# A four-layer network on eight cores: an early dummy exponential, zero products moved into TensorE's waits, and two casts placed ahead of two weight roundings

## Chip, cores, metric

One Trainium2 chip, all 8 of its cores; every core works on its own 512 tokens (2 sequences of 256) and they exchange nothing. The metric is the device time in microseconds of the slowest core, for one launch of the whole network.

## The reference, cut to what matters

Eight blocks in a row, each `x = layernorm(x + block(x))`: attention, mixture of experts, latent attention, mixture, selective scan, mixture, windowed attention, 4-bit multi-layer perceptron. Two of them are touched.

```python
# L3_attn: each head of 8 numbers sees the token itself and the two before it
scores = stack([einsum('bhtd,bhtd->bht', q, shift(k, j)) * scale for j in range(3)], -1)
att = softmax(where(valid, scores, -inf), -1)
y = sum(att[..., j:j+1] * shift(v, j) for j in range(3))
return y @ Wo.T + bo

# L0_ffn: 8 experts of hidden width 256, two chosen per token
h = gelu(x @ w_in[e]);  out = sum over chosen e of gate[e] * (h @ w_out[e])
```

## The kernel before, in words

The stages are blocks of five programs, one for each engine, written out by hand with semaphores. A block ends when all five engines are through with their own program; only then does the next start, and a fresh block shows as a wait on the line of `nc.Block()`, L258. Work of the next stage that needs no result of this one is slotted in where a program calls `ahead(...)`.

**The first mixture (`f0`)** goes in rounds `k`, two for each of 8 experts (`ht` is 2, so `small` is true). In a round TensorE makes a hidden tile of 128x512 (`hidden(k)`, L968 to L972, three products of split numbers), ScalarE applies GELU in place (L916), then either ScalarE (L927) or VectorE (L1178) rounds the tile to its high part `hh`, VectorE subtracts to get the low part `hl` (L1187), and three rounds later TensorE multiplies both by the second weights (`outward`, L62 to L64). `rounded_by_scalar(k)` names the tiles that ScalarE rounds: in this stage k = 0, 1, 2, 3 and then every fourth from 6. Once for each expert ScalarE also rounds the weights of the expert four further on (`split`, L893, written to `w_h`), of which GpSimd makes the low part (L870). In round 5 (`GT`) ScalarE copies the turned gates (`gst`, L930), VectorE takes their low part (L1134), and TensorE broadcasts the first gate (L1002).

**The last attention (`a3`)** computes queries, keys and values, copied out of the accumulator banks by ScalarE (L2082, L2083, L2086), the three products of query and shifted key (VectorE, GpSimd), the sums over a head by a product with a block matrix (L2103, L2105), and subtracts the largest (L2144 to L2150). ScalarE takes the exponential of each sequence (L2090); before it, its program calls `ahead(act)`, which is the last stage's turning of its weights: TensorE turns them (L2210) and ScalarE copies them (L2203). VectorE then sums the three exponentials (`den`, L2153); TensorE turns the sums, 16 columns at a time (L2116); VectorE inverts and widens them (L2158, L2161); TensorE turns them back (L2122); VectorE sums the weighted values (L2165) and multiplies by the inverses (L2169); TensorE makes the output product (L2129), and VectorE and GpSimd the layer norm (L295 to L304, L124, L105).

**Zero products.** `keep_running(bank, n)` has TensorE multiply `n` tiles of zeros (128x256, bf16, L284) into a bank that nobody reads. `a3` calls it with 14 ahead of the first turning of the sums and with 16 as its last work.

**The last stage (`f3`)** starts with 30 such products, ahead of turning the first quantised input (L2270); VectorE quantises (L162 to L183); TensorE makes gate and up products (L2276), ScalarE the SiLU (L2252), VectorE their product (L2319).

Of the kernel before, what the change touches and what calls it, by code (L numbers as in the profile page):

```python
# [13 lines left out]
ACT = mybir.ActivationFunctionType  # L14
# [172 lines left out]
class Program:  # L187
# [521 lines left out]
    def mixture(self, sb, router, act_fn, n_shared, ht, rms=False, biases=False, latent=False,  # L709
# [7 lines left out]
        NE = n_shared + NR  # L717
# [4 lines left out]
        small = H <= 2 * P  # L722
        RAW, WR = (4, 6) if small else (3, 3)
        EARLY = 4 if small else 2
# [74 lines left out]
        def main():  # L799
# [87 lines left out]
            def scalar(act, ahead):  # L887
                def split(e):
                    if e >= RAW:
                        act.wait_ge(w_loaded[e % RAW], 16 * (e // RAW))  # L890
                    if e >= WR:
                        act.wait_ge(o_ps, (e - WR + 1) * ht)
                    act.activation(w_h[:, e % WR, :], w_in[:, e % RAW, :], ACT.Copy).then_inc(w_high, 1)  # L893

                if router == "mlp":
                    act.wait_ge(hid_ps, 1)
                    act.activation(hid_r[:], ps[bR][0:32, :], ACT.Gelu, bias=bg1[:, 0:1]).then_inc(hid_kept, 1)

                def score():
                    act.wait_ge(shifted, 1)  # L900
                    act.activation(te[:], ta[:], ACT.Sigmoid if router == "sigmoid" else ACT.Exp).then_inc(exp_done, 1)

                def rms_high(g):
                    if g:
                        act.wait_ge(rl_done, g)
                    act.activation(RH[:, g, :], ps[bG][:], ACT.Copy, scale=gains[:, g:g + 1]).then_inc(rh_done, 1)

                if rms:
                    rms_high(0)
                if router != "mlp":  # L910
                    score()
                for k in range(NU):
                    e, j = divmod(k, ht)
                    act.wait_ge(h_ps, k + 1)
                    hidden = ps[bH[k % HP]][:]
                    act.activation(hidden, hidden, act_fn, bias=b1[:, k:k + 1] if biases else 0.0).then_inc(h_act, 1)  # L916
                    if k == 0 and router == "mlp":
                        score()
                    if rms and k == 3:
                        rms_high(1)  # L920
                    if small and j == ht - 1 and e + EARLY < NE:
                        split(e + EARLY)
                    if rounded_by_scalar(k):
                        act.wait_ge(h_act, k + 1)
                        if k >= HR:
                            act.wait_ge(o_ps, k - HR + 1)
                        act.activation(hh[:, k % HR, :], hidden, ACT.Copy).then_inc(h_high_act, 1)  # L927
                    if k == GT:
                        act.wait_ge(gt_ps, 1)
                        act.activation(gst[:], ps[bR][0:2 * GK, :], ACT.Copy).then_inc(gt_high, 1)  # L930
                    for r in range(NR):
                        if gate_at(r) == k:
                            act.wait_ge(gbc_ps, r + 1)
                            if r >= GB:
                                act.wait_ge(o_read, r - GB + 1)
                            act.activation(gsb[:, r % GB, :], ps[bG][:], ACT.Copy).then_inc(gbc_kept, 1)
                    if j == ht - 1 and e + EARLY < NE and not small:
                        split(e + EARLY)
                    ahead(act, pieces(k))
                    if n_shared and k == n_shared * ht + LAG - 1:  # L940
                        if biases:
                            act.wait_ge(bias_ps, 1)
                        else:
                            act.wait_ge(o_ps, n_shared * ht)
                        act.activation(acc[:], ps[bO[0]][:], ACT.Copy).then_inc(acc_done, 1)
                ahead(act, slice(1))
                for s in range(S):
                    if latent:
                        act.wait_ge(tail[s].xt_ps, 1)
                        act.activation(self.XH[:, s * T:(s + 1) * T], act_turn[s][:, 0:T], ACT.Identity, bias=self.latent_ln[:, 1:2],  # L950
                                       scale=self.latent_ln[:, 0:1]).then_inc(tail[s].xh_kept, 1)
                    else:
                        tail[s].act(act)
# [1051 lines left out]
    def window_attention(self, sb):  # L2005
# [40 lines left out]
        def main():  # L2046
            q = both(sb, "q", [P, T])
            prod, e, pv = both(sb, "prod", [P, W, T]), both(sb, "e", [P, W, T]), both(sb, "pv", [P, W, T])
            m, den, o, on = (both(sb, n, [P, T]) for n in ("m", "den", "o", "on"))
            rec, recw = both(sb, "rec", [P, KC, H]), both(sb, "recw", [P, KC, H, DH])  # L2050
            bA, bB, bC, bD = [ps[0], ps[4]], [ps[1], ps[5]], [ps[2], ps[6]], [ps[3], ps[7]]
# [27 lines left out]
            def scalar(act, ahead):  # L2079
                for s in range(S):  # L2080
                    act.wait_ge(qk_ps[s], 1)
                    act.activation(q[s][:], bA[s][:, 0:T], ACT.Identity, bias=vec[:, 0:1])  # L2082
                    act.activation(kp[s][:, W - 1:], bA[s][:, T:2 * T], ACT.Identity, bias=vec[:, 1:2]).then_inc(qk_kept[s], 1)  # L2083
                for s in range(S):
                    act.wait_ge(v_ps[s], 1)
                    act.activation(vp[s][:, W - 1:], bB[s][:, 0:T], ACT.Identity, bias=vec[:, 2:3]).then_inc(v_kept[s], 1)  # L2086
                ahead(act)
                for s in range(S):
                    act.wait_ge(shifted[s], 1)
                    act.activation(e[s][:], e[s][:], ACT.Exp, scale=SCALE).then_inc(exp_done[s], 1)  # L2090

            def tensor(pe, ahead):
                for s in range(S):
                    xh, xl = self.XH[:, s * T:(s + 1) * T], self.XL[:, s * T:(s + 1) * T]
                    mm3(nc, bA[s][:, 0:T], wh[:, 0:D], wl[:, 0:D], xh, xl)
                    mm3(nc, bA[s][:, T:2 * T], wh[:, D:2 * D], wl[:, D:2 * D], xh, xl).then_inc(qk_ps[s], 1)
                for s in range(S):
                    xh, xl = self.XH[:, s * T:(s + 1) * T], self.XL[:, s * T:(s + 1) * T]
                    mm3(nc, bB[s][:, 0:T], wh[:, 2 * D:], wl[:, 2 * D:], xh, xl).then_inc(v_ps[s], 1)
                for s in range(S):  # L2100

                    pe.wait_ge(prod_done[s], 1)
                    nc.tensor.matmul(bC[s][:], heads[:], prod[s][:, 0:2, :].rearrange("p j t -> p (j t)"), start=True, stop=True)  # L2103
                    pe.wait_ge(prod2_done[s], 1)
                    nc.tensor.matmul(bA[s][:, 0:T], heads[:], prod[s][:, 2, :], start=True, stop=True).then_inc(s_ps[s], 1)  # L2105
                ahead(pe)
                for s in range(S):
                    pe.wait_ge(v_kept[s], 1)
                    tail[s].pe_residual()
                    nc.tensor.matmul(tail[s].out_ps, one_row[:], bo[:], start=False, stop=False)  # L2110
                self.keep_running(bD[0], 14)
                for s in range(S):

                    pe.wait_ge(den_done[s], 1)
                    for t in range(KC):
                        mm = nc.tensor.matmul(bD[s][:, t * H:(t + 1) * H], den[s][:, t * P:(t + 1) * P], self.idF[:, 0:P:DH],  # L2116
                                              start=True, stop=True)
                    mm.then_inc(dent_ps[s], 1)
                for s in range(S):
                    pe.wait_ge(rec_done[s], 1)  # L2120
                    for t in range(KC):
                        mm = nc.tensor.matmul(bD[s][:, T + t * P:T + (t + 1) * P],  # L2122
                                              recw[s][:, t, :, :].rearrange("p h d -> p (h d)"), self.idF[:],
                                              start=True, stop=True)
                    mm.then_inc(rec_ps[s], 1)
                for s in range(S):
                    pe.wait_ge(on_done[s], 1)
                    for t in range(KC):
                        mm = nc.tensor.matmul(bB[s][:, T + t * P:T + (t + 1) * P], on[s][:, t * P:(t + 1) * P], wo[:],  # L2129
                                              start=False, stop=(t == KC - 1))  # L2130
                    mm.then_inc(tail[s].y_ps, 1)
                self.keep_running(bC[0], 16)

            def vector(dve, ahead):
                v = nc.vector
# [334 lines left out]
```

## Time and profile before

| | us |
|---|---|
| runs of the kernel before | 484.5, 485.77, 516.84 (median 485.77) |
| the profiled execution's own time | 485.06 |
| its span on the slowest core (core 1) | 483.3 |
| spans of the eight cores | 479.8 to 483.3 |
| TensorE busy | 428.9 (89%) |
| VectorE busy | 386.4 (80%) |
| ScalarE busy | 234.2 (48%) |
| GpSimd busy | 201.9 (42%) |

The span is from the first to the last instruction of one core. The busy share of an engine is a mean over eight stages that have different limits, so the two stages touched have to be read by themselves. A row of the time line gives start, duration, engine, line, operation, what is written and read, count, and in brackets how long the engine had been idle before it and who ended that.

### The profile page before, as it was taken

To read this page: it belongs to the slowest core of one execution; us is meant where nothing else is said; L and a number is where in the kernel's file an instruction comes from. 1 tells how busy PE (TensorE), PEld (TensorE's weight loads), DVE (VectorE), ACT (ScalarE), POOL (GpSimd) and SP (SyncE) were. 2 spreads that over 40 slices of the span, in tenths; PEclk is the share of its full clock that TensorE was granted. 3 is DMA by queue.
4 is the path that set the end of the run, shared out by engine and by line. 5 is a ranking of instruction groups with operands and counts; after the bars stand their busy time and mean duration, and the time that the engine had idled before them with its cause. 6 is when DMAs were issued, how large, how long until landed. Compare 5 with 4: busy or idle time off the path is not lost. (4 is left out here: it accounts for less than half of the span.)

```text
span 483.3 us, 6854 instructions; the slowest of 8 cores (479.8 to 483.3 us)
## 1 busy us (share of the span) xinstructions
PE 428.9 (89%) x2330; PEld 315.1 (65%) x2330; DVE 386.4 (80%) x762; ACT 234.2 (48%) x411; POOL 201.9 (42%) x188
## 2 busy tenths in 40 slices
PE   8979899879999998989999985888878999987994
PEld 6757566758888898867777751222246777765673
DVE  5897497677888856388888779999977988858795
ACT  3350775135345434377776276555515777523120
POOL 2864134244444431523664331777731455422101
PEclk9797999998999999999999997899999999999798
DMA  6740200060000001037230070000002230000000
GB/s 148 213 152 1 88 1 1 5 182 0 1 1 1 1 3 23 0 94 169 87 102 0 1 154 0 0 1 0 1 0 93 83 115 1 0 2 0 2 0 23
DMA packets 10875, 21.15 MB, mean 44 GB/s; under 512 B 3060, under 2 KB 5720, under 8 KB 10776
## 3 DMA queue, kind: packets, MB, share of 16 engines
q1 hardware_dynamic: 10376, 18.72, 13.3%
q0 software_dynamic: 320, 1.84, 1.8%
q8 instruction: 19, 0.31, 0.2%
q14 instruction: 16, 0.13, 0.1%
q10 hardware_dynamic: 144, 0.15, 0.1%
HBM read 20.44 MB, written 0.26 MB: 43 GB/s over the span
## 5 line engine op out<-in xcount | busy, mean ns | idle before, releaser
L1187 DVE TENSOR_TENSOR f_hl<-bank,f_hh 128x512 fp32r<-128x512 f32 x92 | 63.1, 688 | 3.9 <-ACT f_hh L927 1.5
L870 POOL TENSOR_TENSOR f_w_l<-f_w_in,f_w_h 128x1024 fp32r<-128x1024 f32 (+1 forms) x19 | 41.0, 2159 | 48.0 <-ACT f_w_h L893 48.0
L1178 DVE CAST f_hh<-bank 128x512 fp32r<-128x512 f32 x66 | 45.5, 689 | 9.5 <-ACT bank L916 8.3
L284 PE MATMUL bank<-still 128*128 128x256 bf16 x382 | 50.2, 287 | 1.4 <-POOL still L324 1.1
L1814 POOL TENSOR_TENSOR m_hc<-m_h,m_cs 128x512 f32<-128x512 f32 x31 | 39.4, 1270 | 23.8 <-DVE m_h L1983 23.8
L880 POOL TENSOR_TENSOR f_acc<-f_acc,f_tmp 128x512 f32<-128x512 f32 x20 | 25.8, 1289 | 49.5 <-DVE f_tmp L1149 49.5
L1905 PE MATMUL bank<-m_hc,idF 128*128 128x512 f32 x64 | 36.9, 666 | 10.0 <-POOL m_hc L1814 10.0
L284 PEld LDWEIGHTS bank<-still 128*128 128x128 bf16 x382 | 38.5, 103 | 10.5 <-issue 3.3
L62 PE MATMUL bank<-f_hh,f_w_h 128*128 128x512 f32 x92 | 40.5, 440 | 4.7 <-DVE f_hl L1187 4.7
L1389 POOL TENSOR_TENSOR a_up_in<-a_up_in 128x256 f32<-128x256 f32 x32 | 24.0, 762 | 49.4 <-DVE a_up_in L1652 49.3
L916 ACT ACTIVATE bank<-bank 128x512 f32<-128x512 f32 x52 | 30.1, 584 | 22.4 <-PE bank L972 22.4
L1983 DVE TENSOR_TENSOR_SCAN m_h<-bank,m_dbu 128x512 f32<-128x512 f32 x32 | 38.7, 1212 | 0.0
L64 PE MATMUL bank<-f_hl,f_w_h 128*128 128x512 f32 x92 | 36.2, 393 | 0.0
L63 PE MATMUL bank<-f_hh,f_w_l 128*128 128x512 f32 x92 | 36.0, 392 | 0.0
L1853 ACT ACTIVATE bank<-m_delta,m_a 128x510 f32<-128x510 f32 x32 | 22.1, 690 | 25.7 <-DVE m_h L1983 23.6
L916 ACT ACTIVATE bank<-bank,f_b 128x512 f32<-128x512 f32 x40 | 26.2, 660 | 14.8 <-PE bank L972 14.3
L1411 ACT ACTIVATE a_pt<-bank 128x512 f32<-128x512 f32 x32 | 18.7, 594 | 25.8 <-PE bank L1533 25.8
L1548 PE MATMUL bank<-a_va,a_pt 128*128 128x65 f32 x256 | 30.9, 275 | 0.0
L1548 PEld LDWEIGHTS bank<-a_va,a_pt 128*128 128x128 f32 x256 | 29.8, 192 | 0.9
L1905 PEld LDWEIGHTS bank<-m_hc,idF 128*128 128x128 f32 x64 | 10.1, 195 | 30.3 <-POOL m_hc L1814 29.5
L1663 DVE TENSOR_REDUCE a_negm<-bank 128x2 f32<-128x512 f32 x32 | 22.0, 688 | 6.4 <-PE bank L1507 5.9
L62 PEld LDWEIGHTS bank<-f_hh,f_w_h 128*128 128x128 f32 x92 | 17.2, 187 | 14.9 <-DVE f_hl L1187 7.1
(379 smaller groups left out, 1101.5 us busy)
## 6 DMA issues: line engine op xcount, KB each, us to landing
f_w_in<-in_f_w SPq DMA_DIRECT2D x19, 512.0 KB, 5.2
a_up_in<-in_a_up SPq DMA_DIRECT2D x5, 512.0 KB, 8.5
f_w_in<-in_f_w SPq DMA_DIRECT2D x8, 256.0 KB, 4.6
m_sel<-in_m_sel POOLq DMA_DIRECT2D x1, 1024.0 KB, 10.9
f_sel<-in_f_sel POOLq DMA_DIRECT2D x3, 256.0 KB, 9.9
a_fw_in<-in_f_w SPq DMA_DIRECT2D x1, 576.0 KB, 6.4
a_cs<-in_a_cs SPq DMA_DIRECT2D x2, 256.0 KB, 7.7
a_wout<-in_a_wout SPq DMA_DIRECT2D x1, 512.0 KB, 11.2
```

The costliest lines, as they stand in the source:

```text
L62: nc.tensor.matmul(out, wh, xh, start=start, stop=False)
L63: nc.tensor.matmul(out, wl, xh, start=False, stop=False)
L64: return nc.tensor.matmul(out, wh, xl, start=False, stop=stop)
L284: self.nc.tensor.matmul(bank[:, 0:T], self.still[:, 0:P], self.still[:], start=True, stop=True)
L870: pool.tensor_tensor(w_l[:, e % WR, :], w_in[:, e % RAW, :], w_h[:, e % WR, :].bitcast(F32), ALU.subtract).then_inc(w_low, 1)
L916: act.activation(hidden, hidden, act_fn, bias=b1[:, k:k + 1] if biases else 0.0).then_inc(h_act, 1)
L1178: v.tensor_copy(hh[:, k % HR, :], hidden).then_inc(h_high, 1)
L1187: v.tensor_tensor(hl[:, k % HR, :], hidden, hh[:, k % HR, :].bitcast(F32), ALU.subtract).then_inc(h_split, 1)
L1548: m = nc.tensor.matmul(out, pt[:, n % NP, k * T + t * P:k * T + (t + 1) * P], va[:, k, h, :], start=(k == 0), stop=(k == KC - 1))
L1814: pool.tensor_tensor(hc[:, q % RC, :], h[:, q % RH, :], cs[:, n % 2, :], ALU.mult).then_inc(hc_done, 1)
L1905: nc.tensor.matmul(ps[bY[k]][:], self.idF[:], hc[:, q % RC, :], start=False, stop=(n == NST - 1)).then_inc(sum_done, 1)
L1983: v.tensor_tensor_scan(h[:, q % RH, :], dA[q % RA], dbu[:, q % RD, :], 0.0, ALU.mult, ALU.add).then_inc(h_done, 1)
```

## The change

Four edits in `a3` and one in `f0`.

- In `a3`, ScalarE takes an exponential of one column (`self.act_pad`, which nobody reads) right after it has copied the values, ahead of the copies of the last stage's turned weights.
- TensorE gets 10 zero products between turning the sums and turning their inverses back, and 9 between that and the output product.
- The zero products at the end of the stage go from 16 to 10.
- In `f0`, ScalarE's rounding of the weights (`split`) comes behind its rounding of the hidden tile in place of ahead of it. This changes the order in rounds 1 and 3 alone: `split` runs in the odd rounds, and of the odd rounds only 1 and 3 are rounded by ScalarE. The other mixtures have `ht` = 4 and are not `small`.

```diff
@@ mixture, scalar
-                    if small and j == ht - 1 and e + EARLY < NE:
-                        split(e + EARLY)
                     if rounded_by_scalar(k):
                         act.wait_ge(h_act, k + 1)
                         if k >= HR:
                             act.wait_ge(o_ps, k - HR + 1)
                         act.activation(hh[:, k % HR, :], hidden, ACT.Copy).then_inc(h_high_act, 1)
+                    if small and j == ht - 1 and e + EARLY < NE:
+                        split(e + EARLY)
@@ window_attention, scalar
                     act.activation(vp[s][:, W - 1:], bB[s][:, 0:T], ACT.Identity, bias=vec[:, 2:3]).then_inc(v_kept[s], 1)
+                act.activation(self.act_pad[:], self.mhalf[:, 0:1], ACT.Exp)
                 ahead(act)
@@ window_attention, tensor
                     mm.then_inc(dent_ps[s], 1)
+                self.keep_running(bC[0], 10)
                 for s in range(S):
                     pe.wait_ge(rec_done[s], 1)
...
                     mm.then_inc(rec_ps[s], 1)
+                self.keep_running(bC[0], 9)
                 for s in range(S):
                     pe.wait_ge(on_done[s], 1)
...
                     mm.then_inc(tail[s].y_ps, 1)
-                self.keep_running(bC[0], 16)
+                self.keep_running(bC[0], 10)
```

## Rows read from the trace of the kernel before

**Rows 1.** All cores: span and mean granted TensorE clock of each.

```profile
core 1: 483.3 us, clock 0.961
core 7: 482.6 us, clock 0.950
```

**Rows 2.** Time line of ScalarE, core 1, last attention.

```profile
436.93 0.49 ACT L2203 ACTIVATE f_wg<-bank 128x384 f32<-128x384 f32 x1 [3.13 <-PE bank L2210]
...
438.57 1.28 ACT L2090 ACT_TABLE_LOAD   x1
```

**Rows 3.** Time line of VectorE, core 1, last attention into the last stage.

```profile
440.74 1.03 DVE L2153 TENSOR_REDUCE a_den<-a_e 128x256 f32<-128x768 f32 x1 [0.77 <-ACT a_e L2090]
...
448.26 0.49 DVE L295 BATCH_NORM_STATS2 a_stats<-bank 128x6 f32<-128x128 f32 x2 [0.98 <-PE bank L2129]
...
450.94 0.73 DVE L105 TENSOR_SCALAR X<-bank,a_meanvar,a_rstd 128x128 f32<-128x128 f32 x2 [0.16 <-POOL a_rstd L124]
452.80 0.42 DVE L162 TENSOR_REDUCE f_absmax<-X 128x16 f32<-128x256 f32 x1 [1.12 <-PEq L258]
```

**Rows 4.** Time line of TensorE, core 1, the same stage.

```profile
443.39 0.62 PE L2116 MATMUL bank<-idF,a_den 128*128 128x16 f32 x4 [0.94 <-DVE a_den L2153]
444.61 1.16 PE L2122 MATMUL bank<-idF,a_recw 128*128 128x128 f32 x8 [0.60 <-DVE a_recw L2161]
447.01 2.07 PE L2129 MATMUL bank<-a_wo,a_on 128*128 128x128 f32 x8 [1.24 <-DVE a_on L2169]
448.87 3.62 PE L284 MATMUL bank<-still 128*128 128x256 bf16 x16
```

**Rows 5.** Stretches of core 1: busy of five engines, then granted clock.

```profile
444.00:446.00 2.00, 1.17 (x9) 0.97 (x8) 2.00 (x6) 0.00 (x0) 0.00 (x0) 0.98 0.00 0
446.00:448.00 2.00, 0.99 (x4) 1.00 (x5) 1.28 (x3) 0.00 (x0) 0.00 (x0) 0.50 0.01 4
```

**Rows 6.** Stretch and time line of core 0, the end of the stage.

```profile
444.00:450.00 6.00, 4.75 (x28) 3.81 (x26) 4.88 (x20) 0.00 (x0) 1.39 (x2) 0.72 0.00 1
450.51 0.42 DVE L162 TENSOR_REDUCE f_absmax<-X 128x16 f32<-128x256 f32 x1 [0.36 <-PEq L258]
```

**Rows 7.** Time lines of core 1, the last stage's start.

```profile
452.79 3.44 PE L284 MATMUL bank<-still 128*128 128x256 bf16 x30 [0.30 <-PEq L258]
456.33 0.20 PEld L2270 LDWEIGHTS bank<-idF,f_xq 128*128 128x128 f32 x2 [0.39 <-DVE f_xq L183]
460.42 0.53 DVE L2319 TENSOR_TENSOR f_h<-bank,f_silu 128x352 f32<-128x352 f32 x1 [0.31 <-ACT f_silu L2252]
```

**Rows 8.** Two long waits of TensorE, core 1, and stretches behind them.

```profile
34.38 0.67 PE L91 MATMUL bank<-X,idF 128*128 128x256 f32 x2 [2.91 <-DVE a_rope_t L675]
36.40:43.00 6.60, 5.99 (x16) 4.62 (x15) 6.46 (x7) 0.00 (x0) 4.53 (x5) 0.50 0.00 0
284.18 1.13 PE L1871 MATMUL bank<-m_xt,m_xp_w 128*128 128x512 f32 x2 [1.63 <-ACT m_xt L1828]
284.20:288.00 3.80, 3.80 (x22) 2.34 (x22) 3.44 (x3) 2.72 (x4) 2.34 (x1) 1.00 0.99 182
```

**Rows 9.** Time line of ScalarE, core 1, first mixture, rounds 1 to 5.

```profile
57.98 0.58 ACT L916 ACTIVATE bank<-bank 128x512 f32<-128x512 f32 x1
58.48 0.62 ACT L893 ACTIVATE f_w_h<-f_w_in 128x512 fp32r<-128x512 f32 x1
59.00 0.59 ACT L927 ACTIVATE f_hh<-bank 128x512 fp32r<-128x512 f32 x1
59.47 0.60 ACT L916 ACTIVATE bank<-bank 128x512 f32<-128x512 f32 x1
60.10 0.60 ACT L927 ACTIVATE f_hh<-bank 128x512 fp32r<-128x512 f32 x1
...
63.62 0.59 ACT L930 ACTIVATE f_gst<-bank 64x512 fp32r<-64x512 f32 x1
```

**Rows 10.** Time line of TensorE, core 1, first mixture.

```profile
65.03 0.50 PE L1002 MATMUL bank<-f_gst,f_sel 64*128 64x512 f32 x1 [0.43 <-DVE f_gst L1134]
```

## Prediction

> **What bounds the kernel now.** I read the cores first, then the time lines of the two stages touched, engine by engine, then the granted clock in short stretches around what I saw there. The metric is the slowest core: core 1 with a span of 483.3, core 7 0.7 behind it [rows 1]. The profiled execution's own time is 485.06, so 1.76 lies around its span, and it stands 0.7 below the median of the runs shown (485.77). I make the sum on core 1 and add 1.76.
>
> In the last attention the order is a chain between ScalarE and VectorE. VectorE has been free since 439.97 when it waits 0.77 for the first exponential; that exponential could not start before 439.85, because a table load of 1.28 stands directly ahead of it [rows 2, 3]. From there VectorE works nearly without a gap until it waits 0.98 for the output product [rows 3]. TensorE meanwhile waits three times: 0.94, 0.60 and 1.24 [rows 4]. The clock is at 2.4 GHz through 444 to 446 and at 1.2 GHz from there [rows 5]. So the output product of 8 instructions runs from 447.01 to 449.08, and the 16 zero products behind it take 3.62 and end at 452.49 [rows 4]. VectorE is done at 451.67 and then idles 1.12, until TensorE's program ends; the last stage starts at 452.80 [rows 3]. On core 0 the mean clock from 444 to 450 is 0.72, so 2 x 0.28 x 6 = 3.4 of it at half speed, and VectorE idles only 0.36 at the border [rows 6]: that is the border's price when TensorE does not hold it up. From its start to the end the last stage hangs on VectorE.
>
> In the first mixture TensorE waits 0.43 for the low part of the gates ahead of the first gate's broadcast [rows 10]; VectorE makes it from what ScalarE copies at 63.62 [rows 9], and behind that broadcast TensorE runs without a wait to the end of the loop, so whatever moves 65.03 moves the stage.
>
> **The change part by part.**
>
> *Dummy exponential.* ScalarE has been idle 3.13 when it starts the first copy of turned weights at 436.93, so since 433.80 [rows 2]. Load 1.28 and an exponential of one column fit in (no row shows one so small; between 0.1 and 0.5 I take 0.2): done by 435.3, 1.6 ahead of the copy. If that cover were gone, what exceeds it would come back on the copies. The copies need no load of their own: none stands between them and the load at 438.57, and they run under the table that was there before. The real exponential then starts at 438.57 in place of 439.85, and takes about 0.8. VectorE is free only at 439.97, so of the 1.28 it gains 0.77 less the usual hand-over: 0.74. The second exponential waits for VectorE's second maximum (done 439.97) and ends about 440.85, ahead of its use. GpSimd starts its products with the exponential, so more than 0.74 earlier. Term: **-0.74**. Next late is VectorE's own work.
>
> *10 and 9 zero products in the waits.* At 2.4 GHz one takes 3.44/30 = 0.115 [rows 7]. In the changed time the second turning of sums starts at 442.65 and ends 443.1; 10 products carry TensorE to 444.2, while the inverses are ready at 443.9: 0.3 late, and the turning back ends 445.3, still ahead of 445.8, when VectorE multiplies by it. 9 more end at 446.2 to 446.3, and the output's operand is ready at 446.2: 0 to 0.1 late. Bounds at 2.4 GHz 0 and 0.3; I take 0. What they do to the clock: no wait above 0.3 is left from 442.4 on where there were 0.94, 0.60 and 1.24. So I expect the clock to stay at 2.4 GHz through the output product. Its first half then takes what four such instructions take at 2.4 GHz, half of 1.16 [rows 4] plus 0.08 hand-over, 0.66, where VectorE now waits 1.25 (447.01 to 448.26). Term: **-0.59** (bounds 0, if the clock falls anyway, and -0.6).
>
> *10 zero products at the end in place of 16.* VectorE then ends at 451.67 - 1.33 = 450.34. TensorE: output product done 447.5, 10 products more, 448.7. So VectorE sets the border, at 0.33 [rows 6]: the last stage starts at 450.67 in place of 452.80. Term of what is left of TensorE's hold-up: **-0.80**. The three together: -2.13 on core 1. On core 0, where the border is not held up, it is about 1.2. Had 16 been kept, they would end by 449.4 at 2.4 GHz and would cost nothing; so the cut gives nothing of its own at that clock, and it opens a wait of TensorE of 2.0 to 2.3 ahead of the last stage.
>
> *What that wait can do.* Behind a wait of 2.91 the clock was at 1.2 GHz, behind one of 1.63 it was not [rows 8]. 2.2 lies halfway, so it may fall at the last stage's start. There 30 zero products stand ahead of the first turning: 3.44, with 0.39 to spare [rows 7]. At 1.2 GHz a zero product takes 3.62/16 = 0.226 [rows 4]. Core 0's low stretch lasted 3.4 [rows 6]; in that time at half speed 15 fewer are done, 1.7, less the 0.39: **+1.3**, and nothing behind gives it back, because VectorE already waits 0.31 for the SiLU that follows from this turning [rows 7].
>
> The Trainium skill ("TensorE: Matmul & The Clock Gate", Part 1) says the clock is lowered after at least one idle window, and that the windows run free of the kernel. By its first half no fall would follow a wait like this one, and the sum would stay at -2.13. The trace speaks against it: all the clock needed here to fall was three waits with work between [rows 4, 5]. With its second half the trace agrees: under the same program core 0 comes back after 3.4, while core 1's last 16 zero products still take 0.226 each up to 452.49 [rows 4, 6].
>
> *First mixture.* In round 1 ScalarE goes GELU 57.98, weights 58.48, tile 59.00, next GELU 59.47 [rows 9]: 0.50, 0.52, 0.47. An instruction that reads what the one before it wrote starts later: GELU 59.47 to its tile 60.10 is 0.63 [rows 9]. In the new order the tile follows its own GELU: 0.63, then 0.50, then 0.52, together 1.65 in place of 1.49. The tile starts at 58.61, 0.39 earlier, and VectorE is free for it; the next GELU 0.16 later. The same in round 3. ScalarE runs without a gap until the copy of the gates at 63.62, so that copy comes 0.3 later, and with it the gates' low part and the broadcast at 65.03. What VectorE gains in rounds 1 and 3 ends in front of the GELU of round 4, which is 0.3 later too. Term: **+0.3**. Bounds: -0.4 (the earlier tile passes through whole) and +0.3. I take the upper, the copy being on ScalarE's own unbroken queue. The weights' low parts come 0.6 later on GpSimd and are used some 8 us later; no DMA moves: the loads wait for GpSimd's low parts, none of which is late.
>
> Sum on core 1 with the clock kept: -2.13 + 0.3 = -1.83, own time 483.2. With a fall at the last stage: -0.5, 484.6.
>
> **Rivals.**
> - *A, forecast: the clock falls at the last stage's start on one or several late cores.* For: the wait of 2.2, halfway. With eight cores in different phases it needs only one of the late ones. If it is core 1, 484.6; if it is core 7, which starts 0.7 lower, about 483.8. I take 484.2. Chance 0.42.
> - *B: the clock stays up everywhere late.* 483.2. Against: all of the slow cores must miss it. Chance 0.28.
> - *C: the mixture gains in place of losing.* The earlier tile moves the gates; with B 482.5, with A 483.5. Against: ScalarE has no gap there. Chance 0.1.
> - *D, slower: the clock falls inside the attention all the same, while the added zero products run.* They sit ahead of both products that the chain needs. If it falls at 444.8, the turning back and the 9 products take twice as long and the output product starts at 447.9, its first half done 449.2: VectorE ends 452.6, the next stage starts 452.95, so +0.15, with the mixture +0.45: 485.5. It turns slower once the fall comes before 445. Against: the waits are filled, though 16 columns is little work in a product. Chance 0.1.
> - *E: two low stretches in the last stage.* 30 x 0.11 - 0.39 = 2.9 and the gate and up products at half speed, 1.2 more: +2.3, 487.3. Against: zero products run back to back, as those did in which core 0's clock came back [rows 6]. Chance 0.05.
> - *F: the dummy does not spare the load.* If the copies brought another table, the load stays: -1.1 alone from the clock. 484.3 to 485.5. Against: no load between copies and exponential now. Chance 0.05.
>
> **How the numbers follow.** Predicted 484.2, case A. Runs of this kernel without a disturbance lie 1.3 apart, which I add in halves. Range 482.5 (C with B) to 485.9 (D with that spread); it leaves out E and the ends. 2% is 9.7, about what a measurement can tell from no change; no case reaches it. Faster by over 2% 0.01, within 0.97, slower 0.02.
>
> **What would show it.** The table load right behind L2086 and none ahead of L2090; VectorE's wait of 0.77 down to hand-over; granted clock 1.00 through the output product on all cores; VectorE, not TensorE, ending the attention; TensorE idle 2.0 to 2.3 ahead of the last 30 zero products, and the clock at 0.50 in them on some cores, with the turning late by 1.3 there; in the mixture L930 and L1002 0.3 later against the stage's start. I am wrong if the clock still falls in the attention, if no core falls behind it, or if L1002 comes earlier.

## The result, and the profile after

The changed kernel takes 484.25 us (median of 20 runs, 483.45 to 486.66), the kernel before 487.15 in its own 20. The ratio is 0.9963, with a 95% interval of 0.9952 to 0.9975: 1.8 us faster, which is clear of the noise and far below 2%. Four of the twenty runs of the kernel before, and some of the later experiments, were disturbed by a lower clock on part of the chip and count in no comparison here. The twenty times of the changed kernel lie in two groups, thirteen from 483.45 to 484.65 and seven from 485.80 to 486.66; the profiled execution, at 485.8, is of the upper one.

The cores first. The slowest is another one, core 3. Spans cannot be compared core by core: the same core ends its value copies in the last attention between 1.2 earlier and 4.3 later in this profile than in the one before. So I compare distances inside a stage.

```profile
core 1: 482.1 us, clock 0.963
core 3: 484.0 us, clock 0.949
```

ScalarE on core 1, the rows that answer to [rows 2]. The load stands right behind the value copies and there is none ahead of the exponential.

```profile
432.96 0.86 ACT L2086 ACTIVATE a_vp<-bank,a_vec 128x256 f32<-128x256 f32 x2
433.84 1.28 ACT L2087 ACT_TABLE_LOAD   x1
435.13 0.20 ACT L2087 ACTIVATE act_pad<-mhalf 128x1 f32<-128x1 f32 x1
436.95 0.49 ACT L2206 ACTIVATE f_wg<-bank 128x384 f32<-128x384 f32 x1 [1.62 <-PE bank L2213]
...
438.47 0.84 ACT L2091 ACTIVATE a_e<-a_e 128x768 f32<-128x768 f32 x1
```

VectorE on core 1 [rows 3]. The wait of 0.77 is gone, the wait for the output product is 0.47 in place of 0.98, the border costs 0.32 in place of 1.12.

```profile
439.91 1.02 DVE L2156 TENSOR_REDUCE a_den<-a_e 128x256 f32<-128x768 f32 x1
440.85 0.41 DVE L2158 TENSOR_TENSOR a_pv<-a_e,a_vp 128x256 f32<-128x256 f32 x1
441.18 1.02 DVE L2156 TENSOR_REDUCE a_den<-a_e 128x256 f32<-128x768 f32 x1
...
446.64 0.50 DVE L295 BATCH_NORM_STATS2 a_stats<-bank 128x6 f32<-128x128 f32 x2 [0.47 <-PE bank L2132]
...
450.37 0.42 DVE L162 TENSOR_REDUCE f_absmax<-X 128x16 f32<-128x256 f32 x1 [0.32 <-PEq L258]
```

TensorE on core 1 [rows 4]. No wait is left between the sums and the output product, which takes 1.16 in place of 2.07. What was a hold-up at the end is now a wait of 2.22.

```profile
442.74 1.25 PE L284 MATMUL bank<-still 128*128 128x256 bf16 x10
443.83 1.06 PE L2124 MATMUL bank<-idF,a_recw 128*128 128x128 f32 x8
444.72 1.15 PE L284 MATMUL bank<-still 128*128 128x256 bf16 x9
445.89 1.16 PE L2132 MATMUL bank<-a_wo,a_on 128*128 128x128 f32 x8
446.88 1.26 PE L284 MATMUL bank<-still 128*128 128x256 bf16 x10
450.36 1.01 PE L284 MATMUL bank<-still 128*128 128x256 bf16 x4 [2.22 <-PEq L258]
```

On core 3 TensorE's 30 zero products, 3.44 in [rows 7], take 5.10, and the first turning follows only then. Core 3's time line of TensorE:

```profile
452.21 5.10 PE L284 MATMUL bank<-still 128*128 128x256 bf16 x30 [2.23 <-PEq L258]
457.15 0.38 PE L2273 MATMUL bank<-idF,f_xq 128*128 128x128 f32 x2
```

Two stretches of the same core (busy time on TensorE, its weight loads, VectorE, ScalarE and GpSimd, then the clock, the DMA share and GB/s). For 0.9 behind the wait the clock is still full, then it is half.

```profile
452.20:453.10 0.90, 0.89 (x9) 0.81 (x10) 0.82 (x4) 0.00 (x0) 0.00 (x0) 1.00 0.00 0
453.30:456.50 3.20, 3.20 (x17) 2.26 (x16) 2.96 (x10) 0.00 (x0) 0.23 (x2) 0.50 0.02 5
```

From the time lines of the eight cores I took four distances: from the end of the value copies (L2086) to the first output product, from there to VectorE's statistics, from the value copies to the last stage's start, and the last stage itself, to VectorE's last instruction.

| | copies to output | output to statistics | copies to last stage | last stage |
|---|---|---|---|---|
| before, 8 cores | 13.20 | 1.08 to 1.26 | 18.07 to 18.99 | 26.97 |
| after, 8 cores | 12.07 | 0.75 | 16.55 | 26.98 on three, 28.18 to 28.32 on five |

So the attention gives 1.5 to 2.4 (2.44 on core 1), and five of eight cores give 1.2 to 1.34 back. In the first mixture the first gate's broadcast [rows 10] starts 13.20 behind the stage's first table load on all eight cores, where it was 12.87, and the turn-out of its sums 34.85 where it was 34.53: 0.33 lost. What VectorE and GpSimd do there is new. Core 1, time lines of ScalarE, VectorE, GpSimd and TensorE:

```profile
64.46 0.59 ACT L930 ACTIVATE f_gst<-bank 64x512 fp32r<-64x512 f32 x1
60.49 1.21 DVE L1124 TENSOR_TENSOR f_ta<-f_te,f_s 128x32 f32<-128x32 f32 x1
60.38 1.27 POOL L870 TENSOR_TENSOR f_w_l<-f_w_in,f_w_h 128x512 fp32r<-128x512 f32 x1 [10.12 <-ACT f_w_h L893]
65.94 0.49 PE L1002 MATMUL bank<-f_gst,f_sel 64*128 64x512 f32 x1 [0.97 <-DVE f_gst L1134]
```

In the kernel before the same VectorE instruction took 0.19, at the end of a GpSimd instruction that had started 1.1 ahead of it:

```profile
60.30 0.19 DVE L1124 TENSOR_TENSOR f_ta<-f_te,f_s 128x32 f32<-128x32 f32 x1
59.18 1.26 POOL L870 TENSOR_TENSOR f_w_l<-f_w_in,f_w_h 128x512 fp32r<-128x512 f32 x1 [9.51 <-ACT f_w_h L893]
```

### The profile page after: what moved, and what is told of

It reads as the page before. It is cut to its first block and busy times, and to the rows that moved or that the text cites. A ratio compares the mean times of both kernels' runs of the same rounds, so it can differ in the third digit from the quotient of the medians.

```text
span 484.0 us, 6881 instructions; the slowest of 8 cores (479.6 to 484.0 us)
## 1 busy us (share of the span) xinstructions
PE 433.6 (90%) x2343; PEld 318.6 (66%) x2343; DVE 387.9 (80%) x762; ACT 234.9 (49%) x412; POOL 202.0 (42%) x188
## 5 line engine op out<-in xcount | busy, mean ns | idle before, releaser
L284 PE MATMUL bank<-still 128*128 128x256 bf16 x395 | 51.9, 286 | 3.3 <-PEq L258 2.2
L284 PEld LDWEIGHTS bank<-still 128*128 128x128 bf16 x395 | 39.7, 103 | 12.4 <-issue 5.0
L1905 PE MATMUL bank<-m_hc,idF 128*128 128x512 f32 x64 | 38.3, 697 | 8.5 <-POOL m_hc L1814 8.5
L1652 DVE TENSOR_TENSOR a_up_in<-bank,a_cs 128x512 f32<-128x512 f32 x32 | 21.1, 686 | 6.3 <-PE bank L1481 6.2
```

The costliest lines, as they stand in the source:

```text
L284: self.nc.tensor.matmul(bank[:, 0:T], self.still[:, 0:P], self.still[:], start=True, stop=True)
L1905: nc.tensor.matmul(ps[bY[k]][:], self.idF[:], hc[:, q % RC, :], start=False, stop=(n == NST - 1)).then_inc(sum_done, 1)
```

## Experiments

Twelve runs. Those for which no ratio is given are one profile each and are read by their stages.

**The mixture's order alone.** The kernel before with the diff of `f0` and nothing else.

> The kernel before with the new order in the first mixture alone. Theory (a tile's rounding that directly follows its own GELU starts 0.63 behind it in place of 0.50, twice, on a ScalarE without a gap, and the gates' copy stands at the end of that queue): the first gate's broadcast L1002 starts 13.20 after the stage's first table load on every core, where it was 12.87, and the turn-out of the sums L1054 34.86 in place of 34.53; the last attention is as before, 19.0 on a core like core 1 from the value copies to the next stage's start, clock falling in it. Rival (the delay comes from the attention's edits or from GpSimd, whose low parts of the weights come later): 12.87, or the broadcast unchanged and the loop longer behind it.

Measured: broadcast at 13.20 to 13.21, turn-out at 34.85 to 34.87 on all eight cores; the attention as before, clock fallen in it on all eight. This is as expected: the loss of 0.33 is this edit's.

**In round 1 alone.** Round 3 keeps its old order.

```diff
-                    if small and j == ht - 1 and e + EARLY < NE:
+                    if small and j == ht - 1 and e + EARLY < NE and k != 1:
                         split(e + EARLY)
...
+                    if small and k == 1:
+                        split(e + EARLY)
```

> The changed kernel with the new order of the first mixture in round 1 alone. Theory (each round in which the tile directly follows its GELU costs ScalarE 0.13 to 0.16 of start, and no other thing does): gates' copy at 11.58 and broadcast at 13.03 to 13.05 behind the first table load, halfway between 12.87 and 13.20; turn-out 34.69. Rival (the whole comes from one of the two rounds): 12.87 or 13.20.

Measured: the gates' copy at 11.59, where before it was 11.46 and in the changed kernel 11.71, so halfway, as expected. But the broadcast is at 13.20 to 13.21: the whole loss, not half. My theory fell here. ScalarE's later queue is real and is not what the broadcast waits for. ScalarE, VectorE and GpSimd of core 1 in this run:

```profile
62.66 0.58 ACT L932 ACTIVATE f_gst<-bank 64x512 fp32r<-64x512 f32 x1
58.81 1.22 DVE L1126 TENSOR_TENSOR f_ta<-f_te,f_s 128x32 f32<-128x32 f32 x1
58.70 1.28 POOL L870 TENSOR_TENSOR f_w_l<-f_w_in,f_w_h 128x512 fp32r<-128x512 f32 x1 [10.14 <-ACT f_w_h L893]
```

VectorE's product of 32 columns starts 0.11 behind GpSimd's subtraction and ends with it. The new order of round 1 makes VectorE 0.4 earlier and GpSimd 0.6 later, and so brings them together. After it VectorE runs without a gap up to the gates' low part. The account comes out by the rows of the changed kernel: VectorE starts 0.4 earlier, this product costs 1.02 more, and a wait of 0.21 and some small gaps behind it go, which leaves 0.3. It is an account by rows; no run keeps GpSimd away from this product.

**The dummy exponential alone**, profiled twice, in the second session also timed.

```diff
+                act.activation(self.act_pad[:], self.mhalf[:, 0:1], ACT.Exp)
                 ahead(act)
```

> The kernel before with the dummy exponential alone. Theory: the exponential starts 4.65 behind the end of the value copies in place of 6.06, and VectorE's operand of the output product is ready 1.1 earlier (12.34 behind the value copies in place of 13.48): 0.8 from the load, 0.3 because VectorE's first product of weights and values no longer meets GpSimd's and takes 0.41 in place of 0.70. The clock still falls in the stage on all or nearly all cores, because TensorE's waits stay; so the output product still takes 1.9 to 2.1 and TensorE's 16 zero products still hold the border up on some cores: the next stage starts 17.0 to 17.9 behind the value copies (before 18.1 to 19.0, the changed kernel 16.55). Rival (the dummy exponential is what keeps the clock, because it shortens TensorE's waits): clock 1.00 through the stage and 16.6 to 16.8.

> The kernel before with the dummy exponential alone, timed. In its profile it left the clock up on five of eight cores, started the last stage 16.55 to 17.05 behind the value copies, and its last stage took 26.98 everywhere. Theory: this one edit gives as much as the whole change or more, 483.5 to 484.2, since the 0.33 of the mixture and the 1.2 to 1.3 of the fall at the last stage's start are absent, against up to 0.5 for a fall inside the attention. Rival (the zero products give a further gain): 485 or more.

Measured: output operand at 12.02 in place of 13.15 behind the copies, as expected, on all 16 cores. The clock fell in the attention on three of eight cores in each run, not on nearly all, so here the rival was half right: the earlier exponential already closes one of TensorE's three waits (0.94), and the fall is spared on most cores. The last stage starts at 16.55 where the clock stays and at 16.93 to 17.06 where it falls. Nowhere does it take more than 26.99. Timed: 484.63, between the 483.5 to 484.2 of the theory and the rival's 485; ratio 0.9971 (0.9958 to 0.9984). This one line gives what the whole change gives, within the interval. TensorE on core 0, where the clock stays, with 16 zero products at the end:

```profile
443.51 1.16 PE L2130 MATMUL bank<-a_wo,a_on 128*128 128x128 f32 x8 [1.25 <-DVE a_on L2170]
444.51 1.91 PE L284 MATMUL bank<-still 128*128 128x256 bf16 x16
447.99 3.44 PE L284 MATMUL bank<-still 128*128 128x256 bf16 x30 [1.57 <-PEq L258]
```

A wait of 1.57 ahead of the last stage, and its zero products take 3.44: no fall, on any of the ten cores that had this wait.

**The zero products alone** (10, 9, 10; no dummy, old order in the mixture).

> The changed kernel without the dummy exponential and with the old order in the first mixture: 10, 9 and 10 zero products alone. Theory: without the earlier exponential TensorE waits 0.94 ahead of the second turning of sums and some 0.1 elsewhere, the clock stays at 1.00 through the stage on all or nearly all cores, the output product takes 1.16, VectorE's statistics start 0.75 behind the output product's start, and the next stage starts 17.7 behind the value copies (16.55 + 1.14). TensorE idles 2.2 ahead of the last stage and the clock falls in its first zero products on about half the cores, whose last stage is 1.2 to 1.35 longer. Rival (both edits are needed for the clock): it falls in the attention on some cores, whose output product takes 2 and stage 18 to 19.

Measured: the clock stays through the attention on all eight cores, output to statistics 0.75, last stage at 17.68 to 17.70, all as expected; the last stage takes 28.31 to 28.32 on cores 1, 3 and 5. The one execution took 486.11.

**The changed kernel without the 10 and the 9.**

> The changed kernel without its 10 and 9 zero products in the waits; 10 at the end. Theory: TensorE waits about 0.5 and 1.2 again, the clock falls in the stage on all or nearly all cores, the output product takes up to 2.1; with 10 zero products at 1.2 GHz (2.3) in place of 16 TensorE no longer ends behind VectorE: the next stage starts 17.1 to 17.3 behind the value copies in place of 16.55. TensorE's wait ahead of the last stage is then short or none, and the clock is low or comes back in its first zero products. Rival (the zero products only fill, and the earlier exponential is what matters): 16.55 to 16.7 with the clock at 1.00.

Measured: a fall in the attention on two cores of eight only (they start the last stage at 17.06); on the six others 16.55, and three of these then take 28.24 to 28.32 for the last stage. I had expected the fall on nearly all cores; the rival came nearer. TensorE on core 1, one of the two:

```profile
447.29 2.08 PE L2130 MATMUL bank<-a_wo,a_on 128*128 128x128 f32 x8 [1.24 <-DVE a_on L2170]
449.16 1.96 PE L284 MATMUL bank<-still 128*128 128x256 bf16 x10
```

So with the exponential in place the filling prevents a loss of 0.4 to 0.5 on a quarter to three eighths of the cores (8 of 24 in three profiles).

**16 zero products in place of 30 at the last stage's start.**

```diff
-                self.keep_running(bank[0][0], 30)
+                self.keep_running(bank[0][0], 16)
```

> The changed kernel with 16 zero products in place of 30 at the start of the last stage. Theory (what costs 1.2 to 1.35 after a fall is the queue of 30 zero products at half speed ahead of the first turning): on cores where the clock falls the turning starts 3.5 to 3.7 behind the stage's start in place of 4.8 to 4.9, and the last stage takes 27.0 to 27.6. Rival (it is the products at half speed that cost): 28.2 or more on these cores.

Measured: the first turning starts at 3.54 on all cores, so the queue is indeed gone, and on cores 1 and 3, low from 449.1 to 452.5, the last stage takes 26.98. But on four cores it takes 28.62 to 28.71: on two of these the clock falls only at 456.4 and 457.0, on two it falls in the zero products and stays low twice as long, 6.8. Then the gate and up products run at half speed, and VectorE waits 1.40 for the SiLU. Core 0, first a stretch with its clock, then VectorE's time line:

```profile
457.00:460.30 3.30, 3.30 (x7) 2.00 (x6) 2.41 (x7) 1.33 (x2) 0.00 (x0) 0.50 0.00 0
```

```profile
461.48 0.53 DVE L2322 TENSOR_TENSOR f_h<-bank,f_silu 128x352 f32<-128x352 f32 x1 [1.40 <-ACT f_silu L2255]
```

The 30 are the price after a fall, and with them no profile shows a low clock under the products that count. Both theories hold, each on its cores.

**GpSimd kept away from VectorE**, to test what the 0.70 against 0.41 of the first weighted product comes from. In the kernel before that product starts in the middle of a GpSimd product (core 1):

```profile
441.69 0.70 DVE L2155 TENSOR_TENSOR a_pv<-a_e,a_vp 128x256 f32<-128x256 f32 x1
441.47 0.64 POOL L2074 TENSOR_TENSOR a_pv<-a_e,a_vp 128x256 f32<-128x256 f32 x1
```

The experiment is the kernel before, with

```diff
+                pool.wait_ge(pv0_done[0], 1)
                 for s in range(S):
                     pool.wait_ge(exp_done[s], 1)
```

> The kernel before, with GpSimd made to wait for VectorE's first product of weights and values before it starts its own four. Theory (VectorE's product takes 0.70 in place of 0.41 because GpSimd works beside it): the first product takes 0.41, and the second sum of exponentials starts 0.3 earlier, 9.3 to 9.4 behind the exponential's start less nothing else; GpSimd's products then come 1.1 later and may hold up the sum over the weighted values. Rival (the 0.70 has to do with where the operand comes from, not with GpSimd): 0.70 again.

Measured: 0.41 on all eight cores, and the second sum of exponentials starts 1.28 behind the first in place of 1.57: the 0.3 is GpSimd's. The collisions only move: the second weighted product and the widening of the inverses now meet GpSimd's later instructions and take 0.82 and 0.97 in place of 0.59 and 0.42, and the output product starts 0.42 later. VectorE and GpSimd on core 2:

```profile
441.88 0.41 DVE L2156 TENSOR_TENSOR a_pv<-a_e,a_vp 128x256 f32<-128x256 f32 x1
443.15 0.82 DVE L2156 TENSOR_TENSOR a_pv<-a_e,a_vp 128x256 f32<-128x256 f32 x1
444.37 0.97 DVE L2162 COPY a_recw<-a_rec 128x256 f32<-128x256 f32 x2
442.37 0.72 POOL L2074 TENSOR_TENSOR a_pv<-a_e,a_vp 128x256 f32<-128x256 f32 x1 [7.93 <-DVE a_pv L2156]
443.05 0.64 POOL L2075 TENSOR_TENSOR a_pv<-a_e,a_vp 128x256 f32<-128x256 f32 x1
443.65 0.90 POOL L2074 TENSOR_TENSOR a_pv<-a_e,a_vp 128x256 f32<-128x256 f32 x1
444.52 0.68 POOL L2075 TENSOR_TENSOR a_pv<-a_e,a_vp 128x256 f32<-128x256 f32 x1
```

**26 zero products at the end in place of 10**, with the mixture as changed, and with its old order.

```diff
-                self.keep_running(bC[0], 10)
+                self.keep_running(bC[0], 26)
```

> The changed kernel with 26 zero products at the end of the attention in place of 10, nothing else. Theory: the clock stays at 1.00 at the last stage's start on all cores, last stage 26.98 on all, start 16.55 behind the value copies; 483.2, 1 less than the changed kernel. Rival: no difference, 484.25, with last stages of 28.2 on some cores.

> The changed kernel with the old order in the first mixture and 26 zero products at the end of the attention in place of 10. Theory: they end 0.2 ahead of VectorE (16.03 against 16.23 behind the value copies), so they hold nothing up, TensorE's wait ahead of the last stage shrinks from 2.23 to 0.5, the clock stays at 1.00 there on all cores and the last stage takes 26.98 on all; the gates' broadcast is back at 12.87. Against the changed kernel 0.33 less on every core and 1.2 to 1.3 less on those on which the clock fell: about 482.9, against the kernel before 0.993 to 0.994. Rival (the fall in the last stage comes from elsewhere, or TensorE now holds the border up): last stage 28.2 on some cores, or it starts later than 16.6.

Measured: TensorE's wait ahead of the last stage is 0.49, and the last stage takes 26.98 to 26.99 on all 16 cores. It starts at 16.55 on 15 of them. So the border is not held up and the fall there is gone. Timed: with the old order 483.78, ratio 0.9949 (0.9933 to 0.9964), a smaller gain than the 0.993 to 0.994 expected; with the new order the ratio is 1.0004 (0.9942 to 1.0067), an interval too wide to say anything. The five fastest of its 13 runs took 482.65 to 483.94, those of the old order 482.63 to 483.96. The 16th core is core 0 of the kernel with the old order: its clock fell at 439.9, as the 14 older zero products ahead of the first turning began. TensorE and VectorE there:

```profile
439.87 3.14 PE L284 MATMUL bank<-still 128*128 128x256 bf16 x14
443.62 0.81 DVE L2161 RECIPROCAL a_rec<-bank 128x32 f32<-128x32 f32 x2 [1.41 <-PE bank L2117]
448.02 3.00 PE L284 MATMUL bank<-still 128*128 128x256 bf16 x26
451.50 0.71 PE L284 MATMUL bank<-still 128*128 128x256 bf16 x5 [0.48 <-PEq L258]
```

They take 3.14 in place of 1.70, and the chain is 1.66 later. This is near rival D's mechanism, on one core, but in zero products that the kernel before has too. It is rare with the attention as changed: of the 48 cores in the six profiles with the exponential and 14, 10 and 9 zero products, this one alone fell there.

**6 in place of those 14**, and the changed kernel timed beside it.

```diff
-                self.keep_running(bD[0], 14)
+                self.keep_running(bD[0], 6)
```

> Old order in the first mixture, the dummy exponential, 10 and 9 zero products in the waits, 26 at the end, and 6 in place of 14 ahead of the first turning of the sums. Theory: on one core of the version with 14 these ran at 1.2 GHz and cost 1.66; with 6 they end by 441.7 even at half speed, before VectorE can use the turned sums, so such a fall costs 0.3 or less; on the other cores the operand of the output product is ready 12.02 behind the value copies as before. 0.993 to 0.995 of the kernel before, about 1 less than the changed kernel. Rival (the 8 taken away open a wait in which the clock falls): the clock falls in the attention on several cores and their output product takes 2.

> The changed kernel, timed beside the next one on the same chip. 0.996 to 0.997 of the kernel before; the clock falls at the last stage's start on three to six of the eight cores, whose last stage takes 28.2 to 28.3.

Measured: the changed kernel 484.42, ratio 0.9972 (0.9960 to 0.9984), the fall at the last stage on cores 1 and 2 only (28.32 and 28.29), fewer than I had said. The version with 6: 484.59, 0.9971 (0.9961 to 0.9981), no better. With fewer zero products the clock falls in the attention on two cores of eight (at 443.2 and 442.6), now while the 10 run ahead of the turning back: the last stage starts at 17.90. The rival was right about the fall; the output product itself takes 1.06 there, the clock being back, and the cost lies in the 10. This is rival D's mechanism. TensorE on core 2:

```profile
442.89 0.78 PE L2117 MATMUL bank<-idF,a_den 128*128 128x16 f32 x4 [0.65 <-DVE a_den L2156]
443.51 2.29 PE L284 MATMUL bank<-still 128*128 128x256 bf16 x10
```

## Why the prediction was right, and where it was not

**Total.** 484.2 said, 484.25 measured. The agreement to 0.1 is largely luck, for three reasons. The sum starts from one execution at 485.06, and the sixteen runs of the kernel before that count have a median of 486.68: by the ratio the change is 1.8, the forecast one was 0.9 from that execution and 1.6 from the median shown. The attention gave 2.44 on core 1 where 2.13 was said, nearly all of it in the first term below. And case A, the fall on a late core, is what the profile at 485.8 shows: core 3 ends its value copies at 435.67, later than core 1 in the kernel before (433.80), and has the fall. The second profile of the changed kernel took 484.31, near the median, and there its slowest core, core 3 with 482.5, takes 26.98 for the last stage; the two cores that fall are earlier ones. That is the mechanism of B, at 1.1 above B's 483.2, because that core ends its value copies at 435.49. What sets how late a core arrives is open, and so is whether it is the fall on a late core that parts the two groups of times.

**Exponential, -0.74 said.** Measured -1.13 to the output product (13.20 to 12.07). Two parts were missed. VectorE starts its sum 0.85 earlier rather than 0.74: with the exponential done 0.6 before, there is no hand-over at all. And 0.30 comes from the product that takes 0.41 in place of 0.70. It now starts at 440.85, between two GpSimd products, and is ahead of the second, which takes 0.90 itself. GpSimd on core 1 of the changed kernel:

```profile
440.06 0.64 POOL L2074 TENSOR_TENSOR a_pv<-a_e,a_vp 128x256 f32<-128x256 f32 x1
440.95 0.90 POOL L2073 TENSOR_TENSOR a_pv<-a_e,a_vp 128x256 f32<-128x256 f32 x1 [0.25 <-ACT a_e L2091]
```

I had seen that GpSimd would start earlier and drawn nothing from it. The run with GpSimd held back shows that the 0.30 is GpSimd's. Load and dummy together, 1.48 said, take 1.28 and 0.20, hidden as said.

**Zero products in the waits, 0 cost and -0.59 said.** The cost was 0: the operand is ready at 12.01 and the product starts at 12.07. The gain on core 1 is 0.50 (statistics 0.75 behind the output product, 0.66 said). That the products keep the clock is shown by the kernel that has them alone, eight cores of eight. What I did not separate is that the exponential alone keeps it on 10 cores of 16, so that on most cores this term was already bought with the first edit.

**The cut from 16 to 10, -0.80 for what TensorE held up, said to give nothing of its own.** Measured 0.80 on core 1 (18.99 to 16.55, less 1.64 at the statistics). Where 16 are kept and the clock stays, the last stage starts at 16.55 all the same. The wait it opens was 2.0 to 2.3 by my sum and is 2.23.

**The fall at the last stage, +1.3, on some cores.** Measured 1.20 to 1.34, on 19 of the 38 cores that had a wait of 2.23 and 30 zero products, over four kernels. Waits of 1.58 gave no fall on ten cores, waits of 0.49 none on 24. That 2.2, halfway between 1.63 and 2.91, "may fall" was the right reading; that it came out at one core in two was not forecast. The same wait gives a fall on half of the cores, and on other cores each time, though all run the same program, so nothing in the kernel decides it. The Trainium skill, "TensorE: Matmul & The Clock Gate", Part 1, says that the windows by which the clock is set run free of the kernel. The trace agrees as far as it can show it: 19 of 38.

**First mixture, +0.3 said, 0.33 measured: right size, wrong step.** I took the upper bound because the gates' copy stands on ScalarE's unbroken queue. That copy is indeed 0.25 later (11.46 to 11.71). But the step "what VectorE gains in rounds 1 and 3 ends in front of the GELU of round 4" failed: VectorE does not wait there. Its small product at L1124 takes 1.21 in place of 0.19 beside GpSimd's subtraction, and the run with the new order in round 1 alone, in which the copy is only 0.13 later, loses the whole 0.33. In the changed kernel ScalarE's delay is hidden behind VectorE's. Without the collision, ScalarE's 0.25 would remain by its own rows; that was not tried, and so the size of the term is right by luck.

**The rivals.** D (a fall inside the attention while added zero products run) did not happen in the changed kernel's two profiles; it happened on two cores of the version with 6, and one core of the version with 26 fell a little before them. C is excluded by the mixture's order alone. F is excluded by the rows above. B occurs core by core, never on all eight; but in the profile at 484.31 it holds on the slowest cores. E, two low stretches in the last stage, appears only with 16 zero products in place of 30, on two cores and as one stretch twice as long. The range's upper end, 485.9, does not follow from its parts: D's 485.5 with half of the spread of 1.3 would be 486.15.

## What to carry to other kernels

Filling TensorE's waits pays only as far as something on the chain then runs at the higher clock; count what an earlier edit has already spared, here ten cores of sixteen with one line. A cut of filler at a stage's end moves a wait ahead of the next stage's filler, and a fall in that queue cost 1.2 to 1.34 here: end the old filler just ahead of the engine that closes the stage. With 26 so placed none of 24 cores had that fall. And when an edit moves a VectorE instruction with two inputs in SBUF against GpSimd's work, in either direction, look at what it will now meet: here it was worth 0.3 as a gain and 0.3 as a loss; a run of its own shows GpSimd's part in the gain, the rows alone that in the loss.

## What the runs showed of the hardware that I had not expected

A VectorE product of 128x32 took 1.21 in place of 0.19 when it started 0.11 behind a GpSimd subtraction of 128x512, and ended with it; one of 128x256 took 0.70 or 0.82 in place of 0.41. "SBUF — State Buffer" in the Trainium skill, under "Who interferes with whom", says that a VectorE instruction with two SBUF inputs contends with a GpSimd instruction that reads SBUF, and that the port pair they share is an exclusive lock. The trace agrees: all of these read both inputs from SBUF, and the small one gains nothing by being small. Where it started near the end of GpSimd's instruction (0.14 of overlap) it still took 0.19, without even that 0.14 added. GpSimd can be the one that waits: its product takes 0.90 in place of 0.64 to 0.73 where VectorE's was ahead of it. And the widening of the inverses, a VectorE copy with one input, took 0.97 for two in place of 0.42 beside GpSimd.

Fewer zero products can be worse than a queue of them at half speed: with 16 in place of 30 the clock was still or again low when the gate and up products ran, 1.64 to 1.73 lost in place of 1.2 to 1.34.
